# Twelve products of ones on TensorE ahead of the first scores

### Which function is being tuned?

```python
def step(S, qkv_c):
    qi, ki, vi = qkv_c
    scores = jnp.einsum('bhtd,bhsd,hts->bhts', qi, ki, mask)
    intra = jnp.einsum('bhts,bhsd->bhtd', scores, vi)
    cross = jnp.einsum('bhtd,ht,bhde->bhte', qi, lam_t, S)
    o = scale * (intra + cross)
    kv = jnp.einsum('bhtd,ht,bhte->bhde', ki, lam_rev, vi)
    return (lam_T * S + kv, o)
```

### What was edited?

Twelve 128x128 products of `ones` by `ones` are put into TensorE's queue between `state_products(2)` and `scores(0)`. They write to the half of bank GB that `fill` names, and nothing reads the result. Two waits stand before them, for the turned q and k of tile 0, which had that bank before. No other queue is changed.

```diff
+            def fill_front(n):
+                pe.wait_ge(p_qT, 1)
+                pe.wait_ge(p_kT, 1)
+                fill(n)
+
...
             fold(1)
             state_products(2)
+            fill_front(12)
             scores(0)
             project(3)
```

### Where does the old version spend its time?

One profiled execution on the slowest core, in us unless ns is written; L12 is line 12 of the kernel. 1 busy time (PEld: TensorE's weight loads), 2 busy tenths in 40 slices (PEclk: granted clock), 3 DMA queues, 4 the chain that ended last, 5 costly groups with the idle time before them and its releaser, 6 DMA issues.

```text
span 188.4 us, 4321 instructions; the slowest of 8 cores (185.8 to 188.4 us)
## 1 busy us (share of the span) xinstructions
PE 171.3 (91%) x1532; PEld 147.4 (78%) x1532; DVE 152.1 (81%) x426; ACT 86.8 (46%) x215; POOL 65.2 (35%) x94
## 2 busy tenths in 40 slices
PE   7789956599999999999999999999999999999793
PEld 7779856488787888878979897789878877878682
DVE  0689999967997998999999998988978887815562
ACT  2088899428746624647244135153331433252250
POOL 5002389964695113323332135114124121210200
PEclk9999999759999999999999999999999999999999
DMA  6899994000000000000000000000000000000000
GB/s 165 168 310 292 307 295 162 3 0 3 0 2 3 0 5 0 0 3 0 0 5 2 3 0 0 3 0 0 5 0 0 0 0 3 0 5 0 0 0 28
DMA packets 4116, 8.36 MB, mean 44 GB/s; under 512 B 512, under 2 KB 1920, under 8 KB 3840
## 3 DMA queue, kind: packets, MB, share of 16 engines
q1 hardware_dynamic: 4096, 8.10, 14.5%
HBM read 7.96 MB, written 0.13 MB: 43 GB/s over the span
## 4 chain that ended last, share of the span: by engine, by line
PE 53%; DVE 22%; issue 14%; ACT 3%; DMA 3%; POOL 3%; DVEq 0%; SPq 0%; POOLq 0%; ACTq 0%
PE EX L1148 18%; PE KB L1210 6%; PE TT L1037 4%; PE EX L1014 4%; DVE wout_f L1683 3%; DMA wqkv_f<-in_wqkv 3%; PE TT L1186 3%; PE GB L1262 2%; DVE we_lo L1769 2%; PE GB L973 2%; PE TT L1090 2%; PE TT L1025 1%; DVE we_f L1747 1%; DVE pr L1563 1%; POOL we_f L427 1%
## 5 line engine op out<-in xcount | busy, mean ns | idle before, releaser
L1683 DVE SCALAR_TENSOR_TENSOR wout_f<-hb,gates,wout_f 128x256 f32<-128x256 f32 x62 | 31.6, 509 | 4.9 <-ACT wout_f L687 1.4
L679 ACT ACTIVATE hb<-EX 128x512 f32<-128x512 f32 x35 | 20.7, 595 | 26.1 <-PE EX L1148 26.0
L1148 PE MATMUL EX<-we_hi,x_hi 128*128 128x512 f32 x70 | 24.0, 424 | 0.7 <-issue 0.5
L1148 PE MATMUL EX<-we_lo,x_hi 128*128 128x512 f32 x70 | 22.1, 396 | 0.0
L1148 PE MATMUL EX<-we_hi,x_lo 128*128 128x512 f32 x70 | 22.0, 395 | 0.0
L1148 PEld LDWEIGHTS EX<-we_hi,x_lo 128*128 128x128 f32 x70 | 13.1, 188 | 3.2
L1148 PEld LDWEIGHTS EX<-we_lo,x_hi 128*128 128x128 f32 x70 | 13.1, 188 | 3.1
L374 POOL TENSOR_TENSOR wqkv_f<-qk,lam_k 128x256 f32<-128x256 f32 x7 | 5.6, 793 | 24.5 <-ACT lam_p L565 14.0
L1148 PEld LDWEIGHTS EX<-we_hi,x_hi 128*128 128x128 f32 x70 | 11.4, 189 | 2.8 <-issue 1.9
L406 POOL TENSOR_TENSOR rs_f<-var_f,mhalf 128x1 f32<-128x1 f32 x9 | 5.5, 612 | 22.5 <-DVE var_f L1617 22.5
L1014 PE MATMUL EX<-qT,kT 32*128 32x128 f32 x128 | 10.2, 302 | 2.8 <-DVE state_a L1551 2.8
(11 more groups left out here) (272 smaller groups left out, 486.4 us busy)
## 6 DMA issues: line engine op xcount, KB each, us to landing
we_f<-in_wexp SPq DMA_DIRECT2D x2, 1024.0 KB, 14.6
wqkv_f<-in_wqkv SPq DMA_DIRECT2D x2, 384.0 KB, 5.1
rw<-in_rows SPq DMA_DIRECT2D x1, 644.0 KB, 16.7
xs<-in_x SPq DMA_DIRECT2D x1, 640.0 KB, 9.7
sbd<-in_wlast SPq DMA_DIRECT2D x2, 256.0 KB, 7.6
kT<-in_wlast SPq DMA_DIRECT2D x2, 256.0 KB, 8.6
c<-in_cst SPq DMA_DIRECT2D x1, 266.5 KB, 6.7
xs<-in_x SPq DMA_DIRECT2D x1, 256.0 KB, 7.3
```

Of the source, the lines that this page charges most:

```text
L679: act.activation(hb[:, g, :], EX[:, g % 2, :], ACT.Gelu_apprx_tanh).then_inc(f_gelu, 1)
L1148: last = pe.matmul(EX[:, g % 2, :], h[:, P * k:P * k + P], w[:, k, group(g)], start=(k == 0 and i == 0), stop=(k == KH - 1 and i == 2))
L1683: dve.scalar_tensor_tensor(out=acc[:, e % 2, :], in0=h, scalar=gates[:, e:e + 1], in1=acc[:, (e + 1) % 2, :], op0=ALU.mult, op1=ALU.add).t ...
```

### How long did it take before?

| what | value |
|---|---|
| time, median of 3 runs | 190.42 us (188.93 to 192.29) |
| time of the profiled execution | 190.17 us |
| its span, slowest core (core 6) | 188.4 us, mean granted clock 0.982 |
| span of the other seven | 185.8 to 186.6 us, clock 0.982 to 0.991 |
| TensorE busy | 171.3 us (91%) |
| VectorE busy | 152.1 us (81%) |
| ScalarE busy | 86.8 us (46%) |
| GpSimd busy | 65.2 us (35%) |

### Did it help?

Change in run time: +0.41%.

| | before | with the twelve products |
|---|---|---|
| time, median of 20 runs each | 190.26 us | 190.86 us |
| ratio to before | | 1.0041, 95% interval 1.0022 to 1.0059 |
| profiled execution, time | 190.17 us | 191.33 us |
| its slowest core | 188.4 us (core 6) | 188.9 us (core 1) |
| its fastest core | 185.8 us | 185.9 us (core 2) |

The account below looks back on a forecast made before the run. The slowest core, core 6 with its late clock fall before heads(0), was taken to set the time. The products add nothing to the path directly and late falls about +0.3 us, giving 190.7 us, range 188.7 to 192.3.

Parts of the forecast that it names:

- The products lie off the path: In TensorE's wait before scores(0): the products end at 27.5 us, scores still start at 29.0, nothing added to the path directly.
- The length of the products: In the 2.85 us wait before the first scores: twelve products take about 1.35 us, from 26.2 to 27.5.
- The early fall is nearly free: Clock drop to 1.2 GHz within 29 to 31 us: VectorE stays busy, and core 1 spans 186.5 us with it.
- The late fall costs a core 0 to 2 us: Clock drop ahead of heads(0): where products prevent an early fall, a late one may come, 0 to 2 us more per core.
- The slowest core already pays it: Core 6, spanning 188.4 us, already has the late fall before heads(0), so the time rises only about 0.3 us.
- The way to the other side: Products hold the clock high through both gaps on every core: slowest span about 186.6 us, time 188.6 us, 1% faster.

### Why the time came out as it did, and what the prediction had right and wrong

The forecast was 190.7 us, unchanged to slightly slower (+0.3 us), with a range of 188.7 to 192.3; measured were 190.86 us against 190.26, ratio 1.0041. Part of the closeness is luck: the forecast started from 190.42 us, the median of three runs, which is 0.16 us more than the 190.26 of all twenty, and that makes up for half of what the added 0.3 us was short of the measured 0.60.

**The main cause.** The products keep TensorE's clock at 2.4 GHz through the wait for the first scores, and the fall to 1.2 GHz that most cores had right behind that wait, where it cost about 0.3 us, moves on most of them to 34 to 43 us, where it costs up to 2.6 us. In the profiled executions seven cores of eight fell early and one late before; with the products none fell early, six late and two not at all. With the two added waits alone, and no product, it was four early and four late at an unchanged time, so the share varies from one execution to the next. The slowest of the cores with a late fall sets the time. When the later gaps too were filled with nine products, no core fell, all spans were 185.5 to 185.8 us, and the kernel took 187.77 us against 189.65: that shows that the late fall is the cost and that the products are not.

**The products lie off the path: right.** The scores start 0.21 or 0.22 us after VectorE's state update on seven of eight cores with the products, as without them, and 0.30 us after it on one; VectorE goes on without idle time. With the two added waits and no product the ratio was 0.9994 (0.9964 to 1.0025).

**The length of the products: half of what it is.** The prediction read four rows of the timeline as four products and took 1.35 us for twelve. A product of these fp32 tiles is two rows: twelve appear as 24 rows and take 2.94 us, so they fill the 2.85 us wait and not half of it. It changed little in the outcome: six products, twelve rows in 1.60 us, not far from the 1.35 us counted on, also kept all eight cores of the profiled execution from the early fall and gave a ratio of 1.0036.

**The early fall is nearly free, as VectorE is busy throughout it: right.** It stretches the time from the first scores to the second tile's product with the carried state (inter(1)) from 14.96 to between 15.22 and 15.34 us.

**The late fall costs a core 0 to 2 us: right in kind, too small.** By the same stretch it is 1.2 to 2.6 us with the twelve products: 1.2 where the clock was back by 40.0 us, 1.9 to 2.6 where it was low until 41.9 us or later. heads(0) takes 1.94 us where it lies wholly at 1.2 GHz and 1.08 us at 2.4 GHz.

**The slowest core already pays it, so little is added: right in kind, undersized.** The term was +0.3 us and it measured +0.60 us by the medians, +0.78 us by the ratio. Over the timed runs about one core per run was over 187.7 us before and 2.9 with the products, and the slowest span was 187.9 us before and 188.65 us with them on average: some runs of before had no such core, and the slowest of several is later than a single one.

**The way to the other side, the clock held through both gaps on every core: with products in front alone it came on two cores of eight,** which gains nothing while the others fall. It was sized well. It was put at 188.6 us from 190.42, 1% faster; filling the later gaps as well gave 1.0% faster.

The Trainium skill, in TensorE: Matmul & The Clock Gate, Part 1: The HAM clock gate, says that the gate is binary, 1.2 or 2.4 GHz, with no ratio between. The profiled executions here agree: a stretch that lies inside a fall shows 0.50 (core 0 before, 31.8 to 36.2 us), stretches without one show 1.00, and the values between are of stretches that a change cuts.

### What carries over to other kernels?

A filler in a wait of TensorE pays only by what the clock would have cost behind that wait. Ask which gap comes next, and whether the work behind it is TensorE's own: here filling the first gap alone cost 0.4%, filling the later ones alone gained 0.6%, and filling both gained 1.0%. In a trace of fp32 products count two rows to a product before you size a filler. With several cores, count how many have the costly case, since the slowest one sets the time.

### What did the runs show of the hardware that was not expected?

- One queue on eight cores meets different falls: before, seven cores fell between 28.7 and 30.7 us and one at 34.9. A profile of one core does not tell which case is the common one.
- Of the sixteen cores in the profiled executions without products (the kernel before, and the one with the two waits alone), each fell exactly once between 28 and 43 us, eleven early and five late. A core that had fallen early passed the later gaps without a second fall. They are shorter there, as the same work takes longer at 1.2 GHz: between 31.8 and 36.2 us TensorE was busy for 3.25 us on core 0 of the kernel before, which was at 1.2 GHz until 36.9, for 3.43 us on core 1, which was back at 2.4 GHz at 33.2, and for 1.58 us on core 6, which fell late. Whether that is the whole reason was not tested.
- The timed runs hold a case that no profiled execution shows. On 34 of the 200 cores of the kernel before the mean clock was 0.968 to 0.973, which makes about 10 to 12 us at 1.2 GHz, against some 7 us at 0.982; so they have more than one fall or a longer one, and where in the kernel is not on record. Those cores span 187.3 us on average, and three of them are over 187.7. With the twelve products no core of 152 is below 0.977.
- Fillers can cost where a fall has already used up TensorE's idle time: with the later gaps alone filled, two of the four cores that fell early took 1.15 us longer to reach inter(1) than cores that did not fall, and TensorE stood still nowhere on them before heads(0). Their clock had fallen before the first scores, and no run separates that from the fillers.
